# The sums of the rotary embedding moved from Pool to VectorE, in PSUM

**Trace summary.** One profiled execution on the slowest core, in us unless ns is written; L12 is line 12 of the kernel. 1 busy time (PEld: TensorE's weight loads), 2 busy tenths in 40 slices (PEclk: granted clock), 3 DMA queues, 4 the chain that ended last, 5 costly groups with the idle time before them and its releaser, 6 DMA issues. The chain is left out here.

```text
span 3036.0 us, 57597 instructions
## 1 busy us (share of the span) xinstructions
PE 2236.6 (74%) x22908; PEld 1307.8 (43%) x22908; DVE 1763.8 (58%) x3370; ACT 1754.5 (58%) x3518; POOL 1976.9 (65%) x1374
## 2 busy tenths in 40 slices
PE   3899899999999999999698524555556555555587
PEld 1456565555556565556465202322223223232244
DVE  8777777777777777775596843433334233343213
ACT  2688888888888888889365403333334333333253
POOL 4899999999999999999372272434334334333300
PEclk9899999999999999999798755666676676676688
DMA  3000000000000000000011110000000000000001
GB/s 114 2 2 2 2 2 2 2 2 2 2 2 2 2 2 2 2 2 2 14 27 36 29 25 20 14 14 14 14 14 15 14 15 14 14 14 15 14 1 34
DMA packets 37190, 39.58 MB, mean 13 GB/s; under 512 B 16241, under 2 KB 25665, under 8 KB 36161
## 3 DMA queue, kind: packets, MB, share of 16 engines
q0 software_dynamic: 16384, 16.81, 3.0%
q1 hardware_dynamic: 20544, 19.15, 2.0%
HBM read 34.35 MB, written 1.57 MB: 12 GB/s over the span
## 5 line engine op out<-in xcount | busy, mean ns | idle before, releaser
L372 POOL TENSOR_TENSOR probs_lo<-probs,probs_hi 128x1024 f16<-128x1024 f32 x512 | 1079.0, 2130 | 6.7 <-ACT probs L407 6.6
L1344 POOL DMA_INDIRECT far<-key_table,placeT x512 | 492.3, 961 | 755.4 <-PE a_ctx L1567 469.3
L447 DVE TENSOR_REDUCE part_max<-aux 128x1 f32<-128x512 f32 x1024 | 696.9, 689 | 244.9 <-PE aux L522 242.5
L406 ACT ACTIVATE probs_hi<-scores 128x512 f16<-128x512 f32 x1024 | 624.9, 610 | 163.1 <-PE scores L559 129.3
L407 ACT ACTIVATE probs<-scores 128x512 f32<-128x512 f32 x1024 | 630.9, 616 | 0.0
L577 PE MATMUL acc<-v,probs_hi 128*128 128x65 f16 x4096 | 450.1, 193 | 2.1 <-POOL probs_lo L372 2.1
L579 PE MATMUL acc<-v,probs_hi 128*128 128x64 f16 x4096 | 451.6, 195 | 0.0
L581 PE MATMUL acc<-v,probs_lo 128*128 128x65 f16 x4096 | 449.9, 193 | 0.0
L558 PE MATMUL scores<-q_a,k_a 128*128 128x512 f16 x1024 | 391.6, 382 | 54.0 <-ACT probs L407 54.0
L577 PEld LDWEIGHTS acc<-v,probs_hi 128*128 128x128 f16 x4096 | 384.2, 97 | 75.5 <-POOL probs_lo L372 2.4
L579 PEld LDWEIGHTS acc<-v,probs_hi 128*128 128x128 f16 x4096 | 381.0, 97 | 76.0 <-issue 0.6
(11 more groups left out here) (280 smaller groups left out, 4238.5 us busy)
## 6 DMA issues: line engine op xcount, KB each, us to landing
far<-key_table,placeT POOLq DMA_INDIRECT x512
e_w<-in_e_w SPq DMA_DIRECT2D x48, 64.0 KB, 1.9
w_stage<-in_wq SPq DMA_DIRECT2D x1, 1024.0 KB, 5.4
w_stage<-in_wq_sw SPq DMA_DIRECT2D x1, 1024.0 KB, 7.4
w_stage<-in_wk SPq DMA_DIRECT2D x1, 1024.0 KB, 4.8
w_stage<-in_wk_sw SPq DMA_DIRECT2D x1, 1024.0 KB, 4.9
cos<-in_cos SPq DMA_DIRECT2D x1, 1024.0 KB, 5.8
sin<-in_sin SPq DMA_DIRECT2D x1, 1024.0 KB, 7.7
```

The costliest lines, as they stand in the source:

```text
L372: pool.tensor_tensor(probs_lo[:, slot], probs[:, wide], probs_hi[:, slot], ALU.subtract).then_inc(pool_low, 1)
L406: act.activation(probs_hi[:, slot, i], bank, ACT.Exp, scale=float(DH0) ** -0.5)
L447: dve.tensor_reduce(part_max[g % 2][:, n % QT, n // QT:n // QT + 1], bank, AX.X, ALU.max).then_inc(aux_free, 1)
L1344: pool.indirect_dma_start(far[m][:, i, :], None, keep["table"], bass.IndirectOffsetOnAxis(ap=placeT[t % PLACES][:, i:i + 1], axis=0)).then ...
```

**Starting point.**

- time, median of 3 runs: 3026.95 us (3015.26 to 3036.95)
- profiled execution: its own time, span: 3037.78 us, 3036.0 us
- busy over the span: TensorE, VectorE, ScalarE, Pool: 2236.6, 1763.8, 1754.5, 1976.9 us
- mean granted TensorE clock, share of full speed: 0.837

**Reference program.**

```python
def rotate(x):                      # even and odd components e, o of a head
    return stack([e * cos - o * sin, e * sin + o * cos])
q = rotate(c_q @ w_up_q.T); k = rotate(c_kv @ w_up_k.T); v = c_kv @ w_up_v.T
scores = einsum('bhqd,bhkd->bhqk', q, k) / sqrt(64)
attn = softmax(scores); out = einsum('bhqk,bhkd->bhqd', attn, v)
out = out @ w_out.T + residual
```

**Patch.** VectorE's product with the cosines still goes to SBUF. Its product with the sines now stays in its PSUM bank, and VectorE adds the two there and writes the sum to SBUF; the bank is given back after the sum. Pool makes only the low half of a rotation, and ScalarE waits for VectorE's sum. One pair of product tiles becomes one ring of two. The old empty switch goes; a new one, WHOLE_STEPS, also empty, would keep the probabilities of some steps whole in f32. With it empty no step uses the f32 values, but VectorE still fills v_whole for each half head (32 copies of 128 x 512) and its column of ones at the start.

```diff
@@ latents, VectorE
                     dve.memset(keep["v"][m][:, :, DH0:DH0 + 1], 1.0)
+                    dve.memset(keep["v_whole"][m][:, :, DH0:DH0 + 1], 1.0)
@@ constants
-VECTOR_STEPS = ()
+WHOLES = 2
+WHOLE_STEPS = ()
@@ heads
-        term = [[sb(f"rope_term{i}{j}", [P, CH], F32) for j in range(2)] for i in range(2)]
+        term = [sb(f"rope_term{i}", [P, CH], F32) for i in range(2)]
@@ heads, Pool
-                def rope_add(r):
-                    kind, h, c = ropes[r]
-                    pool.wait_ge(aux_free, unit_no["rope", (kind, h, c, 1)] + 1)
-                    if r >= ROPED:
-                        pool.wait_ge(lo_ready, r - ROPED + 1)
-                    pool.tensor_tensor(roped[r % ROPED][:], term[r % 2][0][:], term[r % 2][1][:], ALU.add
-                                       ).then_inc(rope_sum, 1)
...
-                work = [(math.floor(rope_at(*rope)) + 1.5, "add", r) for r, rope in enumerate(ropes)]
-                work += [(math.floor(rope_at(*rope)) + 3.5, "rope_low", r) for r, rope in enumerate(ropes)]
-                work += [(n + 1, "low", n) for n in range(ALL) if not by_vector(n)]
+                work = [(math.floor(rope_at(*rope)) + 3.5, "rope", r) for r, rope in enumerate(ropes)]
+                work += [(n + 1, "low", n) for n in range(ALL) if not whole(n)]
@@ heads, ScalarE, high_halves
-                    act.wait_ge(rope_sum, r + 1)
+                    act.wait_ge(aux_free, unit_no["rope", (kind, h, c, 1)] + 1)
@@ heads, VectorE, empty
-                        if r >= 2:
-                            dve.wait_ge(rope_sum, r - 1)
-                        table = keep["sin"] if part else keep["cos"]
-                        dve.tensor_tensor(term[r % 2][part][:], bank, table[:, c * CH:(c + 1) * CH], ALU.mult
-                                          ).then_inc(aux_free, 1)
+                        cols = slice(c * CH, (c + 1) * CH)
+                        if part == 0:
+                            dve.tensor_tensor(term[r % 2][:], bank, keep["cos"][:, cols], ALU.mult
+                                              ).then_inc(aux_free, 1)
+                        else:
+                            dve.tensor_tensor(bank, bank, keep["sin"][:, cols], ALU.mult).then_inc(rope_turned, 1)
+                            if r >= ROPED:
+                                dve.wait_ge(lo_ready, r - ROPED + 1)
+                            dve.wait_ge(aux_free, unit_no["rope", (of, h, c, 0)] + 1)
+                            dve.wait_ge(rope_turned, r + 1)
+                            dve.tensor_tensor(roped[r % ROPED][:], bank, term[r % 2][:], ALU.add
+                                              ).then_inc(aux_free, 1)
...
+                        dve.tensor_copy(v_whole[h % 2][:, tiles, 0:DH0], rows)
                         dve.tensor_copy(v[h % 2][:, tiles, 0:DH0], rows).then_inc(v_own, 1)
```

More of the change, by code:

```diff
@@ L258, with whole, whole_steps, split_steps @@
 QRING = 4
-VECTOR_STEPS = ()
[L262 to L274, removed]
+WHOLES = 2
+WHOLE_STEPS = ()
+def whole(n):
+    return n % STEPS in WHOLE_STEPS
+def whole_steps(n):
+    return sum(whole(i) for i in range(n))
+def split_steps(n):
+    return sum(not whole(i) for i in range(n))
 def rope_at(kind, h, c):
@@ L317, in heads @@
         kb = keep["k_b"]
-        v = keep["v"]
+        v, v_whole = keep["v"], keep["v_whole"]
         probs = sb("probs", [P, WIDE, 2, CH], F32)
         probs_hi = sb("probs_hi", [P, SLOTS, 2, CH], F16)
+        probs_whole = sb("probs_whole", [P, WHOLES, 2, CH], F32)
         probs_lo = sb("probs_lo", [P, SLOTS, 2, CH], F16)
-        term = [[sb(f"rope_term{i}{j}", [P, CH], F32) for j in range(2)] for i in range(2)]
+        term = [sb(f"rope_term{i}", [P, CH], F32) for i in range(2)]
         roped = [sb(f"roped{i}", [P, CH], F32) for i in range(ROPED)]
@@ L331, in heads @@
         aux = [ps(f"aux{i}", [P, CH], F32) for i in range(AUX)]
[L332 to L336, removed]
+        (aux_full, aux_free, rope_turned, hi_ready, lo_ready, shift_ready, scores_ready, probs_ready, low_ready,
+         probs_used, inv_ready, norm_ready, v_own) = (
+            sem(n) for n in ("aux_full", "aux_free", "rope_turned", "hi_ready", "lo_ready", "shift_ready",
+                             "scores_ready", "probs_ready", "low_ready", "probs_used", "inv_ready", "norm_ready",
+                             "v_own"))
         ident, ident16 = keep["ident"], keep["ident16"]
@@ L343, in heads @@
         rope_no = {r: n for n, r in enumerate(ropes)}
+        wholes = [n for n in range(ALL) if whole(n)]
         def chunk(kind, h, c):
@@ L369, in low_half @@
                 def low_half(n):
-                    slot, wide = n % SLOTS, pool_steps(n) % WIDE
+                    slot, wide = n % SLOTS, split_steps(n) % WIDE
                     pool.wait_ge(probs_ready, 2 * n + 2)
                     pool.tensor_tensor(probs_lo[:, slot], probs[:, wide], probs_hi[:, slot], ALU.subtract
-                                       ).then_inc(pool_low, 1)
-                work = [(math.floor(rope_at(*rope)) + 1.5, "add", r) for r, rope in enumerate(ropes)]
-                work += [(math.floor(rope_at(*rope)) + 3.5, "rope_low", r) for r, rope in enumerate(ropes)]
-                work += [(n + 1, "low", n) for n in range(ALL) if not by_vector(n)]
+                                       ).then_inc(low_ready, 1)
+                work = [(math.floor(rope_at(*rope)) + 3.5, "rope", r) for r, rope in enumerate(ropes)]
+                work += [(n + 1, "low", n) for n in range(ALL) if not whole(n)]
                 for _, kind, n in sorted(work):
-                    if kind == "add":
-                        rope_add(n)
-                    elif kind == "rope_low":
+                    if kind == "rope":
                         rope_low(n)
@@ L396, in exponentials @@
                 def exponentials(n):
-                    slot, wide = n % SLOTS, pool_steps(n) % WIDE
+                    slot, wide = n % SLOTS, split_steps(n) % WIDE
                     if n >= SLOTS:
                         act.wait_ge(probs_used, n - SLOTS + 1)
-                    if not by_vector(n) and pool_steps(n) >= WIDE:
-                        act.wait_ge(pool_low, pool_steps(n) - WIDE + 1)
+                    if split_steps(n) >= WIDE:
+                        act.wait_ge(low_ready, split_steps(n) - WIDE + 1)
                     for i in range(2):
@@ L406, in exponentials, with whole_exponentials @@
                         act.activation(probs_hi[:, slot, i], bank, ACT.Exp, scale=float(DH0) ** -0.5)
-                        act.activation(bank if by_vector(n) else probs[:, wide, i], bank, ACT.Exp,
+                        act.activation(probs[:, wide, i], bank, ACT.Exp, scale=float(DH0) ** -0.5
+                                       ).then_inc(probs_ready, 1)
+                def whole_exponentials(n):
+                    m = whole_steps(n)
+                    if m >= WHOLES:
+                        act.wait_ge(probs_used, wholes[m - WHOLES] + 1)
+                    for i in range(2):
+                        tile = 2 * n + i
+                        act.wait_ge(scores_ready, tile + 1)
+                        act.activation(probs_whole[:, m % WHOLES, i], scores[tile % SCORES][:], ACT.Exp,
                                        scale=float(DH0) ** -0.5).then_inc(probs_ready, 1)
@@ L412, in _ @@
                 for _, kind, n in sorted(work):
-                    if kind == "exp":
+                    if kind == "exp" and whole(n):
+                        whole_exponentials(n)
+                    elif kind == "exp":
                         exponentials(n)
@@ L474, in normalise @@
                                       ).then_inc(norm_ready, 1)
[L476 to L480, removed]
-                dve.wait_ge(keep["rope_in"], 2 * 16)
[L483 to L488, removed]
+                dve.wait_ge(keep["rope_in"], 2 * 16)
+                for _, kind, arg in units:
+                    if kind == "norm":
                         normalise(arg)
@@ L549, in score @@
                     if tile >= SCORES:
[L550 to L554, removed]
+                        pe.wait_ge(probs_ready, tile - SCORES + 1)
                     key = 2 * (n % KPAIR) + i
@@ L568, in weigh @@
                         pe.wait_ge(norm_ready, g - 1)
-                    if by_vector(n):
-                        pe.wait_ge(vector_low, vector_tiles(n) + i + 1)
+                    if whole(n):
+                        pe.wait_ge(probs_ready, 2 * n + i + 1)
                     elif i == 0:
-                        pe.wait_ge(pool_low, pool_steps(n) + 1)
+                        pe.wait_ge(low_ready, split_steps(n) + 1)
+                    m = whole_steps(n) % WHOLES
                     high, low = v[h % 2][:, kt, 0:DH0 + 1], v[h % 2][:, kt, DH0 + 1:]
@@ L576, in weigh @@
                         out = acc[g % 2][:, t * (DH0 + 1):(t + 1) * (DH0 + 1)]
```

(12 more changed lines are left out.)

**Effect.** Slower: a run takes 1.2% more time than it did.

The kernel after takes 3059.9 us (median of 10 runs, 3041.79 to 3068.33) against 3025.19 us before (10 runs): ratio 1.0115, 95% interval 1.0089 to 1.0142. It is 35 us slower. The profiled execution after took 3047.68 us with a span of 3045.9 us, so the two traces show 10 us of the 35; in them the last matmul into acc, the end of the attention of layer 0, starts at 1449.8 us before and at 1476.4 us after, 26.6 us later, and the stages behind it, which the change doesn't touch, took less time in the second trace.

What follows compares the result with a forecast made beforehand. Pool, with 1401 us of work in the first attention, was taken as the bound. Of its 162 us of sums TensorE would allow about 105, less 10 for held banks: 3027 - 95 = 2932 us, range 2888 to 2985.

Steps and rivals of the forecast that it cites:

- Pool set the pace before: In the first attention Pool is busy 399.10 of 400 us, and its work of 1401 us is about the stage's length.
- 162 us of sums on it lay on the path: First attention: the change takes 128 sums, 162.2 us wholly on the path, from Pool, whose work falls to 1239 us.
- The price of the sum on VectorE, 687 ns: Each of 128 rotation sums, reading one bank and one SBUF tile, costs VectorE 687 ns, so 88 us.
- TensorE has 30 of 400 us idle: First attention: TensorE comes next after Pool and gives way by at most about 105 us over 1401 us.
- VectorE has room: First attention: with sums and 32 more value copies VectorE's load rises from about 1050 to about 1160 us, below Pool's.
- Ten microseconds taken off for TensorE waiting before held banks: Rotation steps: the bank is held through two VectorE operations instead of one, so TensorE sometimes waits; 10 us taken off.
- The slower way that was named: Rotations on VectorE hold up the maxima behind them; 1.6 us for each of 128, 3070 us; slower by over 1%: 0.04.

**Why the prediction was wrong.**

The forecast was 2932 us, faster by 95 us; the kernel became 35 us slower, 3059.9 against 3025.2 us. The main cause: VectorE's new sum of 0.69 us, with 0.13 us of waiting before it, stands ahead of the negated row maximum of nearly every query chunk (62 of 64). TensorE turns that maximum into a row with four small matmuls, the shift; they come next in its fixed order, so it stands idle until the maximum is there. TensorE's wait at the shift grew from 48.0 to 111.4 us. With this one reduction of 0.16 us moved ahead of the rotation, and nothing else altered, the wait is gone and the changed kernel takes 2944.6 us, 0.972 of the kernel before.

Point by point:

- **That Pool set the pace before, and that 162 us of sums on it lay on the path.** Right as to the pace: Pool was busy 399 of 400 us and is busy 347 after, and with the reduction moved in the kernel before, where Pool keeps its sums, the time stays (ratio 0.998, interval 0.996 to 1.001). What the 162 us are worth shows when the reduction stands ahead in both kernels: moving the sums then gains 77 us (3021.9 to 2944.6), where 95 were forecast, and TensorE is busy 393.6 of 400 us. So TensorE does come next, as the prediction said.
- **The price of the sum on VectorE, 687 ns, read from a sum of the same form.** Right: 692 ns. It holds for a sum of a PSUM bank and an SBUF tile only; with both products in SBUF it took 2339 ns beside Pool's work, and the kernel 3309 us.
- **That TensorE has 30 of 400 us idle, about 105 us over the stage, and gives way by as much once Pool is relieved.** This is the step that failed. It took the whole idle time of TensorE for waiting behind Pool. By the waits view before, 54 us of the stage were waiting for score banks, which Pool's relief could give back, and 48 us were waiting for VectorE at the shift, which it couldn't. The 54 us were given back, to 0.5. The other wait was lengthened by the very work that was moved, by 63 us, more than the gain.
- **That VectorE has room, 1160 us of work in a stage of 1400.** True (1088 us measured, from 90 to 1480 us) and beside the point. What counted was not its load but what stood in its queue ahead of something that another engine was waiting for. Its 32 useless copies of the values, taken out, changed little: 3044.1 us, and the wait stayed at 111.6 us.
- **Ten microseconds taken off for TensorE waiting before held banks.** For held banks the size is about right where it can be seen: with the reduction moved in both kernels, TensorE's waits behind a rotation's bank are 11.8 us with VectorE's sums and 3.3 us with Pool's. In the kernel as changed the waits view lists none. What had no term at all is the shift: 62 waits, each about 1.0 us longer on the mean.
- **The slower way that was named, with a chance of 0.04 for any slower kernel: VectorE's order holds up TensorE, 205 us at 1.6 us for each of 128 rotations, 3070 us.** The kind of cause was right. The place was not: the cost lies not at all 128 rotations, through maxima behind them and full banks, but at the 62 rotations of queries right ahead of a shift. That 3070 us lies close to the 3060 measured is luck, since the 1.6 us were assumed and the 128 are the wrong count.

A second part was not foreseen at all. In the kernel as changed, 13 of the 30 waits of 1.8 to 2.3 us at the shift are followed by a granted clock of 0.50, the 1.2 GHz level; in the kernel before there were 5 such falls, behind waits of about 2.5 us for score banks. The clock lost in the stage is 24.3 against 8.6 us. With the reduction moved the falls inside the stage are gone together with the waits, so the runs don't tell the cost of the one from the other. The terms read from the traces (+63 us at the shift, -54 at the score banks, +7 for the bank of the values, -2 for TensorE's waits for Pool's remainders, +16 of clock, and a first score 6 us later, likely because VectorE now makes the first sums as well, which was not tested) add up to about 36 us, where the end of the stage moved by 26.6 us in the traces and the medians by 35. Some of the terms overlap; how is left open. Whether the held bank costs anything by itself in the kernel as changed wasn't measured cleanly either.

**What to carry to other kernels.**

When a bottleneck engine is relieved, split the next engine's idle time by what ended it: here only the waits that led back to the relieved engine came back. Work that is moved to an engine with spare time delays all that stands behind it in that engine's order, so look for the small result there that another engine waits for, and put it ahead. In this kernel neither half gains anything alone (moving the sums gave a ratio of 1.0115, moving the reduction 0.9984), and both together give 0.972.

**What the runs showed of the hardware.**

A VectorE sum of two SBUF tiles, 128 x 512 in f32, took 692 to 693 ns where it met no Pool work. Over all 128 sums the median was 2097 ns and the longest 7597 ns, over several of Pool's instructions of 2.1 us back to back; of the 88 sums over 1000 ns, 79 ended 0.55 us after such a series ended. Pool's subtractions kept their pace (2141 ns). The same sum with one operand in PSUM took 691 to 693 ns in all 128 cases. The in-place product in the bank took 694 ns, against 686 into SBUF.

Waits of TensorE of about 2.2 us in the midst of dense work were followed in 13 of 30 cases by a fall of the granted clock from 1.00 to 0.50 and back, and each fall took 1.7 us of full-speed time from the clock. In the kernel before with only the reduction moved, 11 such falls cost nothing that shows in the time (ratio 0.998), since Pool was the bound there. The Trainium skill, "TensorE: Matmul & The Clock Gate", section "HAM oscillation — how this bites in real kernels", tells of a loop that pays this in every tile; the trace agrees in kind only, since here fewer than half of the waits were followed by a fall.
